# Four list buffers, scatters ahead of weight gathers, and second layers drawn forward at the end of a routed layer on eight cores

## What was changed

List inputs get four buffers instead of two, and `list_mm` takes the groups of two steps before instead of one. In the routed loop, GpSimd issues the scatters of the last step first, then row gathers, then weight gathers; scaled tiles have four buffers instead of three. A table `SECOND` gives the second layers of each step: three behind as before, but two of them at step 65, and the others drawn forward. The last tile is turned by TensorE between the halves of the second layer before it, instead of by a DMA. At the start, the loads of the second to fourth row tile wait for parts of the query weights, and the gate's weights load later. Weight copies 0 to 3 instead of 0 to 2 run in the key stage; `fc[1]` and `fc[2]` load at tiles 8 and 28 of the second normalisation instead of 3 and 14.

```diff
-LAG = 3
+SECOND = {n: [n - 3] for n in range(3, NTILE)}
+SECOND[NTILE - 4] = [NTILE - 7, NTILE - 6]
+SECOND[NTILE - 3] = [NTILE - 5]
+SECOND[NTILE - 2] = [NTILE - 4, NTILE - 3]
+SECOND[NTILE - 1] = [NTILE - 2, NTILE - 1]
...
                 for i in range(4):
+                    if i > 0:
+                        y.wait_ge(s_wq[min(i + 1, 3)], 16)
                     y.dma_start(out=xr[i][:], in_=x_in[i*128:(i+1)*128, :]
...
-                    if c < 3:
+                    if c < 4:
                         copy13(c)
...
-                    if n == 3:
+                    if n == 8:
                         g.dma_start(out=fc[1][:], in_=wsrc(fc_in[1])).then_inc(s_fc[1], 16)
-                    if n == 14:
+                    if n == 28:
                         g.dma_start(out=fc[2][:], in_=wsrc(fc_in[2])).then_inc(s_fc[2], 16)
...
                 for n in range(NTILE):
+                    for m in SECOND.get(n - 1, ()):
+                        y_scatter(m)
+                    for m in range(5 if n == 0 else n + 7, n + 8):
+                        if m < NTILE:
+                            g_rows(m)
                     if later(n) is not None:
                         g.wait_ge(t_r3, n + 1)
                         load13(later(n))
-                    if n >= LAG and later(n - LAG) is not None:
-                        g.wait_ge(t_ry, n - LAG + 1)
-                        load2(later(n - LAG))
-                    for m in range(5 if n == 0 else n + 7, n + 8):
-                        if m < NTILE:
-                            g_rows(m)
-                    if n > LAG:
-                        y_scatter(n - LAG - 1)
-                for n in range(NTILE - LAG - 1, NTILE):
-                    y_scatter(n)
+                    for m in SECOND.get(n, ()):
+                        if later(m) is not None:
+                            g.wait_ge(t_ry, m + 1)
+                            load2(later(m))
+                for m in SECOND[NTILE - 1]:
+                    y_scatter(m)
...
+                def last_turn():
+                    n = NTILE - 1
+                    t.wait_ge(s_hrow, n + 1)
+                    for c in range(NC_K):
+                        ins = t.transpose(TB[:, c*128:(c+1)*128],
+                                          hr_b[n % 3][:, c*128:(c+1)*128], ident[:])
+                    ins.then_inc(t_tu, 1)
...
-                    for c in range(2 * q - 2, 2 * q):
+                    for c in range(2 * q - 4, 2 * q - 2):
                         if 0 <= c < 2 * NT:
                             t.wait_ge(s_ab, c + 1)
-                            t.matmul(LT[:, 0:NV*TCOL], a_b[c % 2][:], b_b[c % 2][:],
+                            t.matmul(LT[:, 0:NV*TCOL], a_b[c % 4][:], b_b[c % 4][:],
...
-                    if n == NTILE - 1:
-                        layer2(n - 3)
-                        layer2(n - 2)
                     layer1(n)
-                    if LAG <= n < NTILE - 1:
-                        layer2(n - LAG)
-                layer2(NTILE - 2)
-                layer2(NTILE - 1)
+                    for m in SECOND.get(n, ()):
+                        layer2(m)
...
-                        if c >= 2:
-                            v.wait_ge(t_ls, c - 1)
+                        if c >= 4:
+                            v.wait_ge(t_ls, c - 3)
...
-                    if n >= 3:
-                        s_.wait_ge(s_ys, 16 * (n - 2))
+                    if n >= 4:
+                        s_.wait_ge(s_ys, 16 * (n - 3))
```

More of the change, by code:

```diff
@@ L117, in build_program @@
         ys = overlay([(f"ys{i}", DM, F32) for i in range(4)])
-        gt2, gt3, gt4, gt5, ht3, hr2 = overlay([
+        gt2, gt3, gt4, gt5, ht3, hr2, yb3 = overlay([
             ("gt2", DM, BF16), ("gt3", DM, BF16), ("gt4", DM, BF16), ("gt5", DM, BF16),
-            ("ht3", DM, BF16), ("hr2", DM, BF16)])
+            ("ht3", DM, BF16), ("hr2", DM, BF16), ("yb3", DM, F32)])
         es.enter_context(nc.sbuf_tensor("region_b", [128, NC_K * DM], BF16))
@@ L151, in build_program @@
             ("wf", 2 * NT, F32)])
-        _o, a0, a1, b0, b1 = overlay([
-            ("o_pad", 9 * 512 + 2048, BF16), ("a0", 128, BF16), ("a1", 128, BF16),
-            ("b0", NV * TCOL, BF16), ("b1", NV * TCOL, BF16)])
+        _o, *ab = overlay([("o_pad", 9 * 512 + 2048, BF16)]
+                          + [(f"a{i}", 128, BF16) for i in range(4)]
+                          + [(f"b{i}", NV * TCOL, BF16) for i in range(4)])
         ht0, ht1, ht2, _h2, sR, g0, g1, g2, gt0, gt1 = overlay([
@@ L164, in build_program @@
         g_b, gt_b = [g0, g1, g2], [gt0, gt1, gt2, gt3, gt4, gt5]
-        ht_b, a_b, b_b = [ht0, ht1, ht2, ht3], [a0, a1], [b0, b1]
-        hr_b, y_b = [hr0, hr1, hr2], [yb0, yb1, yb2]
+        ht_b, a_b, b_b = [ht0, ht1, ht2, ht3], ab[:4], ab[4:]
+        hr_b, y_b = [hr0, hr1, hr2], [yb0, yb1, yb2, yb3]
         w13 = [wA13, wB13, wC13]
@@ L210, in build_program @@
         hbank = lambda n: Pm[1 + n // 2][:, (n % 2) * 512:(n % 2 + 1) * 512]
-        s_ident, s_tri, s_cst = sem("s_ident"), sem("s_tri"), sem("s_cst")
-        s_gbt, s_gw, s_pay = sem("s_gbt"), sem("s_gw"), sem("s_pay")
+        s_ident, s_cst = sem("s_ident"), sem("s_cst")
+        s_gw, s_pay = sem("s_gw"), sem("s_pay")
         s_wq = [sem(f"s_wq{i}") for i in range(4)]
@@ L218, in build_program @@
         s_x = [sem(f"s_xrow{i}") for i in range(4)]
+        s_htv, t_tu = sem("s_htv"), sem("t_tu")
         s_zst, s_cv, s_ab, t_ls = sem("s_zst"), sem("s_cv"), sem("s_ab"), sem("t_ls")
@@ L236, in build_program @@
         s_evt, s_silu, s_hb, s_ye = sem("s_evt"), sem("s_silu"), sem("s_hb"), sem("s_ye")
-        s_lg, s_th, s_oh, s_pos = sem("s_lg"), sem("s_th"), sem("s_oh"), sem("s_pos")
+        s_lg, s_th, s_oh = sem("s_lg"), sem("s_th"), sem("s_oh")
         s_tab, s_sel = sem("s_tab"), sem("s_sel")
@@ L241, in build_program @@
                                       sem("t_gk"))
-        t_f, t_r, t_tr, t_g, t_rank, t_cnt = (sem("t_f"), sem("t_r"), sem("t_tr"),
-                                              sem("t_g"), sem("t_rank"), sem("t_cnt"))
+        t_f, t_r, t_tr, t_g, t_rank = (sem("t_f"), sem("t_r"), sem("t_tr"),
+                                              sem("t_g"), sem("t_rank"))
         t_h1, t_h3, t_y = sem("t_h1"), sem("t_h3"), sem("t_y")
@@ L277, in _ @@
                 y.dma_start(out=ident[:], in_=ident_in).then_inc(s_ident, 16)
-                y.dma_start(out=tri[:], in_=tri_in).then_inc(s_tri, 16)
-                y.dma_start(out=gbt[:], in_=gbt_in).then_inc(s_gbt, 16)
+                y.dma_start(out=tri[:], in_=tri_in).then_inc(s_ident, 16)
+                y.dma_start(out=gbt[:], in_=gbt_in).then_inc(s_ident, 16)
                 for i in range(4, NT):
@@ L371, in _ @@
                         g_turn(n + 5)
-                    h_turn(n)
+                    if n < NTILE - 1:
+                        h_turn(n)
             @block.gpsimd
             def _(g):
-                g.dma_start(out=gw_v[:, :, 0:8],
-                            in_=gwt_in.rearrange("(c p) f -> p c f", p=128)
-                            ).then_inc(s_gw, 16)
                 for k in range(4):
@@ L415, in _ @@
                     xt_group(k)
+                g.dma_start(out=gw_v[:, :, 0:8],
+                            in_=gwt_in.rearrange("(c p) f -> p c f", p=128)
+                            ).then_inc(s_gw, 16)
                 g.memset(zero[:], 0.0).then_inc(s_zero, 1)
@@ L488, in _ @@
                     ln2_scale(n)
-                    if n == 3:
+                    if n == 8:
                         g.dma_start(out=fc[1][:], in_=wsrc(fc_in[1])).then_inc(s_fc[1], 16)
-                    if n == 14:
+                    if n == 28:
                         g.dma_start(out=fc[2][:], in_=wsrc(fc_in[2])).then_inc(s_fc[2], 16)
-                for e in range(3, NE):
+                for e in range(4, NE):
                     copy13(e)
@@ L541, in y_scatter @@
                             ap=tidx[:, t:t+1], axis=0),
-                        in_=y_b[n % 3][:], in_offset=None, compute_op=OP.add
+                        in_=y_b[n % 4][:], in_offset=None, compute_op=OP.add
                         ).then_inc(s_ys, 16)
@@ L695, in turn @@
                     if n == 0:
-                        t.wait_ge(s_ident, 16)
+                        t.wait_ge(s_ident, 48)
                         t.wait_ge(s_gkf, 1)
@@ L778, in layer1 @@
                         ins.then_inc(t_r1 if m == 0 else t_r3, 1)
+                def last_turn():
[5 more added lines that the diff above has]
+                    ins.then_inc(t_tu, 1)
                 def layer2(n):
                     k = ORDER[n]
-                    t.wait_ge(s_ht[n % 4], 16 * (n // 4 + 1))
+                    if n < NTILE - 1:
+                        t.wait_ge(s_ht[n % 4], 16 * (n // 4 + 1))
+                    else:
+                        t.wait_ge(s_htv, 1)
```

(30 more changed lines are left out.)

## The program it belongs to

```python
x = L0_attn_x                                   # 8 x 4096 x 1024, f32
h = layernorm(x)                                # attention without a score matrix
query, key_, value = h @ Wq, h @ Wk, h @ Wv
gq = sum(query * softmax(query / 32), axis=1)
p = gq[:, None] * key_
gk = sum(p * softmax(p / 32), axis=1)
x = x + query + (gk[:, None] * value) @ Wr
h = layernorm(x)                                # shared expert + best 2 of 6 routed experts
w, idx = top_k(sigmoid(h @ gate_w.T + gate_b), 2);  w = w / (w.sum(-1) + 1e-8)
ge = sum(one_hot(idx, 6) * w[..., None], axis=1)
y = sum(ge[:, e] * ((silu(h @ ew1[e].T) * (h @ ew3[e].T)) @ ew2[e].T) for e in range(6))
out = x + y + (silu(h @ fc1.T) * (h @ fc2.T)) @ fc3.T
```

## Baseline

| | |
|---|---|
| median of 3 runs | 1722.58 us (1715.48 to 1722.88) |
| the profiled execution | 1712.05 us; span of its slowest core 1710.5 us |
| spans of cores 0 to 7 | 1665.0, 1668.4, 1672.0, 1710.5, 1668.3, 1679.5, 1685.2, 1663.4 us |
| TensorE busy, slowest core | 1526.2 us, 89% |
| TensorE waits for list inputs (L804) | 38.8 us in 32 waits; 38.2 to 39.3 us on the other cores looked at |
| mean granted clock, 575 to 610 and 645 to 680 us | 0.70 and 0.60 of full speed |
| last weight copy starts | 738.72 us; first gather of expert weights 762.64 us |
| first expert tile on TensorE | 887.67 us |
| inputs of one list step on VectorE | 575.54 to 577.52 us, after an addition from 574.93 us |
| from 1655 us to the end | TensorE busy 24.9 us of 56; scatters start at 1660.75, 1671.80, 1679.00, 1686.16, 1692.76 and 1699.65 us |

### Profiler output for the unedited kernel

The page is one execution under the profiler, slowest core; times in us unless marked ns, Lnnn a source line. Parts: engine busy times, 40 slices in busy tenths (PEclk is TensorE's granted clock), DMA queues, the critical chain, the costliest instruction groups (busy, mean ns, idle before and its releaser), DMA issues.

```text
span 1710.5 us, 21807 instructions; the slowest of 8 cores (1663.4 to 1710.5 us)
## 1 busy us (share of the span) xinstructions
PE 1526.2 (89%) x7443; PEld 686.6 (40%) x7443; DVE 549.0 (32%) x956; ACT 420.1 (25%) x569; POOL 479.3 (28%) x513
## 2 busy tenths in 40 slices
PE   2999999898899686999996999999993899999993
PEld 0444444344444232444442444444441334444441
DVE  1777777475545353432221111111110011111100
ACT  1786355044441000111110222221220112221221
POOL 3115455122110000010001344444440334444331
PEclk9999999899999786899998999999997899999997
DMA  9996999599759999986567677777999998688785
GB/s 188 214 225 138 195 114 113 71 264 288 248 89 114 125 146 156 171 163 225 201 218 210 122 127 128 125 130 132 257 264 86 143 175 140 124 130 126 110 215 79
DMA packets 220347, 277.51 MB, mean 162 GB/s; under 512 B 170768, under 2 KB 171024, under 8 KB 217296
## 3 DMA queue, kind: packets, MB, share of 16 engines
q0 software_dynamic: 49312, 159.22, 56.2%
q1 hardware_dynamic: 170928, 116.90, 29.7%
HBM read 618.13 MB, written 110.36 MB: 426 GB/s over the span
## 4 chain that ended last, share of the span: by engine, by line
PE 73%; DMA 17%; DVE 4%; issue 3%; POOL 1%; ACT 1%; DVEq 0%; SPq 0%; POOLq 0%; ACTq 0%
PE P L774 23%; PE P L790 11%; DMA out<-yb,tidx 11%; PE P L757 8%; PE P L732 6%; PE P L739 6%; PE P L647 6%; PE P L622 5%; PE P L688 4%; DMA ln_rows<-ln 2%; DMA wq_sb<-wq 2%; PE P L676 1%; DMA out<-xs 1%; DMA gt<-g 1%; DVE b L1065 1%
## 5 line engine op out<-in xcount | busy, mean ns | idle before, releaser
L1158 DVE TENSOR_TENSOR hr<-sR,P 128x1024 bf16<-128x1024 f32 x69 | 84.3, 1222 | 690.9 <-PE P L774 618.5
L1315 ACT ACTIVATE yb<-P,tw 128x1024 f32<-128x1024 f32 x69 | 76.9, 1114 | 460.8 <-PE P L790 345.0
L774 PE MATMUL P<-wA,gt 128*128 128x512 bf16 x736 | 165.4, 384 | 13.9 <-DMA gt<-g 13.9
L774 PE MATMUL P<-wC,gt 128*128 128x512 bf16 x736 | 165.6, 384 | 6.9 <-DMA wC<-ew_bf,widx 6.9
L774 PE MATMUL P<-wB,gt 128*128 128x512 bf16 x736 | 162.6, 379 | 0.0
L539 POOL DMA_INDIRECT out<-yb,tidx x69 | 111.6, 1617 | 148.7 <-DMA out<-yb,tidx 135.9
L757 PE MATMUL P<-fc,hb 128*128 128x512 bf16 x512 | 136.5, 430 | 0.0
L1294 ACT ACTIVATE silu<-P 128x512 f32<-128x512 f32 x64 | 38.2, 597 | 352.1 <-PE P L732 352.1
L622 PE MATMUL P<-wq_sb,xT 128*128 128x512 bf16 x512 | 119.2, 388 | 5.1 <-DVE w L886 2.8
L732 PE MATMUL P<-xT,fc 128*128 128x512 bf16 x512 | 122.6, 383 | 0.0
L739 PE MATMUL P<-xT,fc 128*128 128x512 bf16 x512 | 120.9, 379 | 0.0
(11 more groups left out here) (171 smaller groups left out, 1596.9 us busy)
## 6 DMA issues: line engine op xcount, KB each, us to landing
ew_bf<-ew POOLq DMA_DIRECT2D x6, 4096.0 KB, 75.6
out<-xs SPq DMA_DIRECT2D x40, 512.0 KB, 14.6
xr<-x SPq DMA_DIRECT2D x32, 512.0 KB, 9.1
xs<-x SPq DMA_DIRECT2D x32, 512.0 KB, 11.5
ew_bf<-ew POOLq DMA_DIRECT2D x6, 2048.0 KB, 26.8
ln_rows<-ln SPq DMA_DIRECT2D x32, 256.0 KB, 11.1
xT<-xt POOLq DMA_DIRECT2D x7, 1024.0 KB, 57.0
ys<-out SPq DMA_DIRECT2D x12, 512.0 KB, 11.4
```

Of the source, the lines that this page charges most:

```text
L774: ins = t.matmul(Pm[1 + m][:, h*512:(h+1)*512], gt_v[n % 6][:, c, :], w13_v[k][:, m, c, h*512:(h+1)*512], start=(c == 0), stop=(c == NC_K ...
L1158: v.tensor_tensor(out=hr_b[n % 3][:], in0=sR[:], in1=Pm[2][:], op=OP.mult).then_inc(s_hrow, 1)
L1315: s_.activation(out=y_b[n % 3][:], in_=Pm[0][:], func=AF.Copy, scale=tw[:, i:i+1]).then_inc(s_yev, 1)
```

## Timing with the edit

Faster: a run takes 3.7% less time than it did.

The changed kernel takes 0.9627 of the time before, with a 95% interval of 0.9556 to 0.9698: from 1722.7 us that is 64 us less, to about 1658 us. The first of these is the profiled one, and its cores span 1624.4, 1618.1, 1624.6, 1643.3, 1642.1, 1657.8, 1613.3 and 1625.5 us. The forecast was 1622 us.

What follows compares the result with a forecast made beforehand. TensorE and VectorE taking turns at the lists was the main loss; 60 us there, 15 at the end and 4 at the start, less 5 to 8, gave 1597 us typical; with 25 us excess, 1622 us, between 1592 and 1655.

Steps and rivals of the forecast that it cites:

- the sum for a typical core: Whole kernel: savings less what the transfers give back take a typical core from 1670 to about 1597 us.
- The excess of the slowest core: Routed stage: 40 us, a scatter holding up a second layer at a change of weights; perhaps 20 stay, 25 when timed.
- the list stage: Shared expert's three slabs: VectorE and TensorE overlap instead of taking turns; 60 us saved of 80 us lost.
- all of it lies on the path: List saving: it counts in full, since weight copies end at 762 us, 125 us ahead of the first expert tile.
- the query weights come 4 us sooner: Start: these weights hold TensorE for 29.8 us; loaded nearly alone they come some 4 us sooner.
- the squeezed transfers give back 5 to 8 us: After the lists: weight copies end about 25 us sooner, and squeezed transfers may lose 5 to 8 us of the gain.
- the end saves 15 us: Kernel's end: the last scatter starts about 5 us after TensorE stops instead of 20 us, saving 15 us.
- a fourth buffer of scaled tiles gives 10 us more slack: Routed stage: 10 us more slack against late scatters, so perhaps 20 us of the slowest core's 40 us excess stay.
- The feared way to the slower side: Changes of expert: waiting scatters hold weight gathers back by 45 us, twice, giving 1735 us; slower had 0.03.

## Afterwards

### Why the prediction was wrong

Faster was right; 1622 us, a gain of 100 us, was not. The measured gain is 64 us. What failed is the sum for a typical core: it was to span 1597 us, and the middle of the eight cores spans 1625 and 1630 us in the two executions. The excess of the slowest core over that was 33 and 21 us, where 20 to 25 us had been said. In the sum, the end was mis-sized (15 us said, 6.2 us measured), and the cost of a weight copy that runs into the normalisation was put at nothing (8.8 us measured). A loss of 9.6 us among the routed tiles was put at nothing as well; but the sum starts from one profiled execution, which lies low, and this loss is not shown to come of the change.

The prediction took 72.5 us from a typical core and 20 us more from the slowest core's excess; between the two profiled executions the mean core lost 45.4 us of its span.

**The main cause of the gain is the list stage, and its mechanism was foreseen.** Taking the list products two steps behind, with four buffers, made a list step 2.59 us instead of 6.0 us and the shared expert 360.8 us instead of 420.6 us: 59.8 us on the mean core, where 60 us had been counted. With everything of the change but the lists, the profiled execution took 1720.2 us, and its mean span was 55.8 us above that of the whole change.

**That all of it lies on the path, as the weight copies end 125 us ahead of the first expert tile, was right in its size and wrong in its reason.** With the list buffers alone put into the kernel before, only 29.7 us came out of the shared expert, and the kernel took 0.9789 of the time before. The copies' end was the wrong thing to look at. What mattered is what runs beside them: the output rows that have to be loaded back. On one core the four loads in question took 26.6 to 48.2 us instead of 4.5 to 7.0 us, so that TensorE waited 43.2 us, in two waits, for additions that waited for them. The other half came from moving a weight copy and two loads of shared weights out of the way, which the prediction did not count as a gain at all: with these put back to their old places in the changed kernel, the shared expert took 386.8 us. The four loads of output rows are still slow in the changed kernel, 20.6 to 37.4 us; they are issued sooner, and land in time. That the fewer copies bring this about is argued from their times; copy and loads were not moved singly. The Trainium skill (DMA: Bandwidth & Descriptors, Queues, rings and completion order) says that each DMA engine takes turns between the queues it has work for; that loads of one queue become late beside copies of another agrees with it, with medians of 6.0 and 40.9 us for the twelve loads of that core.

**That the query weights come 4 us sooner was right, and nothing was left of it.** The folded matrix ends 6.6 us sooner. But the normalisation takes 158.2 us instead of 149.4 us, because the fourth weight copy now runs into it and holds up its stores. With the copies and loads put back it took 149.5 us. This term was missing from the sum.

**That the squeezed transfers give back 5 to 8 us had nearly the size, 8.8 us, and the wrong reason.** The third tile waits 18 to 27 us for a gather of weights that stands behind three row gathers. With weight gathers issued first the way to the first second layer fell from 46.0 to 36.9 us, about the 37.2 us of before. With the lists left as they were before and all else changed, so that the transfers were not squeezed, the wait stayed at 17 to 29 us. So it is the order of the gathers. With each weight buffer loaded only once the wait was 18 to 20 us, so the traffic of weights adds a few us at most.

**That the end saves 15 us was mis-sized: 6.2 us.** TensorE's end had been put at about 1679 us on the slowest core; the trace has it at 1684.2 us, so the last scatter started 15.4 us behind it and not 20 us. On the mean core it started 14.1 us behind, and now 7.8 us. Issuing the scatters first is what does it: in the old order, with the second layers drawn forward, 28.2 us passed after TensorE, against 18.9 us.

**That a fourth buffer of scaled tiles gives 10 us more slack, so that 20 us of excess stay, had the wrong mechanism.** The buffer did what was said: the waits for it went from 35.6 us on the slowest core to 2.8 us. But the longest routed stage went from 738.4 to 740.1 us. The stall is the transfer of the next expert's weights at a change of expert, on a few cores in each execution; what it stops is only a question of what waits first. Before, the scatters were late and held a second layer; after, the weights are late and hold a first layer for 30.7 us. With each weight buffer loaded only once every core's routed stage was 692.5 us and the kernel took 0.9494 of the time before, about 1624 us. That the excess came out near the forecast was luck, as far as the runs show: in seven other executions of the kernel before it was 9 to 36 us, so no drop of it is shown. The mean routed stage was 710.6 to 715.2 us in every variant that has the weight transfers, and 705.6 us in the one profiled execution of the kernel before.

The feared way to the slower side, gathers held back by scatters at the changes of expert, is there but is the smaller part. On one core of the changed kernel the gather in question was issued at 1241.62 us, 12.6 us after its buffer came free at 1229.06 us and behind a scatter that GpSimd waited for; it took 42.4 us, and TensorE waited 30.7 us. With weight gathers first, 29.0 and 25.7 us were still waited for weights on two cores, on one of them for a gather issued 0.9 us after its buffer came free.

Between the two profiled executions the differences on a typical core add up: 8.8 us less at the end, 8.8 us in the normalisation, 9.6 us among the routed tiles, 2.3 us more at their beginning, and 2.6 us better at the start make 26.9 of the 27.1 us missing. The 9.6 us may be those executions' and not the change's.

What stays open: why some cores stall at a change of expert and others don't, in one and the same execution, and how far the transfers of the eight cores slow each other. A kernel with the weight transfers of one core only was not tried. With the lists and the moved copies as the only changes one core had a routed stage of 766.5 us; that rests on one profiled execution.

### What to carry to other kernels

When a wait between two engines is taken out of a stage, look for the loads that the stage had been late enough to hide, not only for the end of the longest transfer: here half of what the shared expert gained hung on moving a weight copy and two loads out of the way. More buffers at the place that waits don't end a stall that comes from a transfer elsewhere; they hand it to the next user of that transfer, so cost a stall by leaving the transfer out. And on an engine that issues gathers in one order, a gather that moves nothing still costs the wait of all that stands before it.

### What the runs showed of the hardware

With each weight buffer loaded only once, all eight cores had the same routed stage, 692.5 us to a tenth, while in the changed kernel, with new weights, it was 699.5 to 740.2 us: TensorE's own time here repeats exactly, and the spread between cores is that of transfers. Ahead of the stalls, TensorE was busy for 243.00 us of 243 at a granted clock of 1.00 (the first figure behind the length, and the third from the end), on the slowest core of the changed kernel with all eight cores at work:

```profile
897.00:1140.00 243.00, 243.00 (x1128) 110.19 (x1126) 29.30 (x24) 50.06 (x47) 106.96 (x93) 1.00 0.73 141
```
